# q, k, v in column groups by chunk, scores as row groups into four banks, and the prefix ahead of tile 0

## The chip, the cores and the metric

The kernel runs on eight cores of one Trainium2 chip. Each core has TensorE for matrix products, VectorE, ScalarE and GpSimd for elementwise work, and a SyncE queue that issues the transfers here. Nothing is exchanged between the cores. The metric is the device time of the slowest core, in microseconds; the time of a kernel is the median over its runs.

## The reference

One transformer layer with the norms behind the sums: attention whose scores are masked but not put through a softmax, then a mixture of experts. Four sequences of 2048 tokens, 256 features, one head of 16 that is repeated 16 times ahead of the output projection.

```python
qkv = ids @ qkv_w.T + qkv_b            # 3 * 16 columns
q, k, v = split(qkv, 3)
wei = einsum('btd,bsd->bts', q, k)
wei = where(tril, wei, 0.0)            # causal, no softmax
out_h = einsum('bts,bsd->btd', wei, v)
x1 = layernorm(x + tile(out_h, 16) @ proj_w.T + proj_b)
...
shared = sum over 2 experts of gelu(x1 @ up.T) @ down.T
probs = softmax(x1 @ router_w.T); the 4 largest of 16 are the gates
routed = sum over 16 experts of gate * gelu(x1 @ up.T) @ down.T
out = layernorm(x1 + shared + routed)
```

Since there is no softmax, attention is linear: for a chunk of 128 tokens the earlier tokens act through a 16x16 matrix, the sum of k·vᵀ over all of them (the "state"), and only the chunk's own 128x128 scores need the mask.

## The kernel before, in words

Two cores share a sequence; each owns 1024 tokens, two tiles of 512, each of four chunks of 128. The 1024 tokens that stand ahead in the sequence (the prefix, two loads of 512) are needed only through their state; a factor `follows`, 0 or 1, switches it off on the core that owns the first half. The order of every engine's work is written out by hand at the end of its block; engines meet at semaphores.

Tokens arrive transposed, features on the partitions, as `x_t` and `pre_t`. The front of the kernel is everything ahead of `opening()`:

- `front_qkv(p)` and `project`: for tile p, k, v and q together (48 columns) for two 64-partition blocks of `att[p][QKV_PS]`, alternate chunks in alternate blocks, 256 tokens wide. For tile 0 this goes in two halves, each on its own load (`xt0_in`, `xt_in[0]`), with two warm products between.
- `front_q`, `front_kv`: copies to `q_t` (16 rows and a row of ones, 512 tokens) and `kv_t` (32 rows, 512 tokens), one for each block. For tile 0 VectorE takes k, v and ScalarE takes q; for tile 1 ScalarE takes both.
- `front_tok`: four transpositions of 32 rows give k and v by token (`k_tok`, `v_tok`); `front_scores`: four products with 16 rows into one bank; `front_mask`: VectorE multiplies with `causal`, two chunks at a time.
- `prefix_kv`, `prefix_tok`, `prefix_state`: the same for the prefix, in four column groups (four chunks, 32 output partitions each); eight products with the k of a chunk as weights sum the state into `att[0][STATES]`, five copies side by side, to which `front_ds` adds the tile's own chunks, so that chunk c sees what stands ahead of it.
- `front_within` (masked scores by v) and `front_across` (state by q, four products of 17 rows into four 32-partition groups of `att[p][OUT]`; the row of ones puts a 1 beside each chunk's output, which takes in the bias of the projection), then `front_o` (split into a high and a low part for the fp32r products), `residual` (x transposed back into the banks of the projection) and `front_proj`.
- `proj_heads` (VectorE) and `proj_stack` (TensorE) sum the projection weights over the 16 heads and stack them; `w_hi`, `w_lo` are the result.
- `front_moments`, then centring and scaling: for tile 0 ScalarE does chunks 0, 1 and 3 (`centre`, `scale`, list `BY_ACT`), VectorE does chunk 2. `front_x1t` transposes the normalised tokens, `front_x1` copies them to `x1t_hi`, `front_x1lo` makes the low part.

`opening()` then starts the expert network of tile 0 and slips in tile 0's router and tile 1's projection and norm; `tile(0)` and `tile(1)` are the rest of it: six up products of 512 columns and twelve down products for each of 18 experts. `warm` and `keep` are products with zeros whose result nobody reads. SyncE issues the loads in this order: `kvq`, tile 0 in two halves, the prefix in two, `proj_rout`, tile 1 in two, twelve weight loads.

Of the kernel before, what the change touches and what calls it, by code (L numbers as in the profile page):

```python
# [32 lines left out]
QKV = KV + HS  # L33
BLOCK = 2 * QD
NB = P // BLOCK
# [20 lines left out]
WARM = (9, 2, 4)  # L56
# [3 lines left out]
def build(nc, xt, xt_prefix, kvq, proj_rout, up_t, down_t, out):  # L60
    ctx = ExitStack()
    with ctx:
# [37 lines left out]
        b_kvq, b_pre, follows = (kvq_sb[:, KH * QKV + i:KH * QKV + i + 1] for i in range(3))  # L100
# [5 lines left out]
        q_t, kv_t = sb("q_t", [HS + 1, T]), sb("kv_t", [KV, T])  # L106
# [9 lines left out]
        state = sb("state", [HS + 1, NCH, QD])  # L116
# [19 lines left out]
        acc = [bank(f"acc{i}") for i in range(2)]  # L136
        up_ps = [bank(f"up_ps{i}") for i in range(NUP)]
        m0, m1, m2 = (bank(f"m{i}") for i in range(3))
# [5 lines left out]
        xt0_in = sem("xt0_in")  # L144
# [22 lines left out]
        qkv_ps, tok_ps, ds_ps, scores_ps = sem("qkv_ps"), sem("tok_ps"), sem("ds_ps"), sem("scores_ps")  # L167
# [5 lines left out]
        ones_done, q_done, ohi_done = sem("ones_done"), sem("q_done"), sem("ohi_done")  # L173
# [64 lines left out]
        att = [(m0, m1, up_ps[1], m2, acc[1]), (up_ps[2], acc[1], up_ps[2], up_ps[2], acc[1])]  # L238
        QKV_PS, SCORES, TOKENS, STATES, OUT = 0, 1, 2, 3, 4
        pre_ps = (up_ps[0], up_ps[2])  # L240
        wst_ps_bank = up_ps[1]
        NST = NCH + 1

        proj_at = (((m0, 0), (acc[0], 0), (m2, 0), (up_ps[0], 0)), ((m0, 0), (acc[0], 0), (m2, 0), (acc[1], 0)))
# [15 lines left out]
        def tokens_kv(ps, part):  # L260

            return ps[:, 0:NCH * KV].rearrange("p (c f) -> p c f", c=NCH)[:, :, part * HS:(part + 1) * HS]
# [4 lines left out]

        def block_rows(ps, g, a, b):

            return ps[g * BLOCK + a:g * BLOCK + b, 0:HALF].rearrange("p (c t) -> p c t", c=NCH // NB)  # L270

        def block_tokens(buf, g):

            return buf.rearrange("p (c g t) -> p g c t", c=NCH // NB, g=NB)[:, g]

        @block.sync
        def _(sp):
# [46 lines left out]
        def _(pool):  # L324
# [11 lines left out]
            for buf, value in ((causal[:, :], 1.0), (mhalf[:, :], -0.5), (probs[:, :, :], -1.0), (chosen[:, :, :], -1.0)):  # L336
# [7 lines left out]
                               base=-HS * (QD + 1), pattern=[[0, NCH], [1, QD]], channel_multiplier=QD).then_inc(consts, 1)  # L344
# [29 lines left out]
        def _(act):  # L374
# [5 lines left out]
            def front_q(p):  # L380

                act.wait_ge(qkv_ps, p + 1)
                for g in range(NB):
                    rows = slice(g * BLOCK + KV, g * BLOCK + QKV)
                    act.activation(block_tokens(q_t[0:HS, :], g), block_rows(att[p][QKV_PS], g, KV, QKV), ACT.Identity,
                                   bias=b_kvq[rows, :]).then_inc(q_done, 1)

            def front_kv(p):

                for g in range(NB):  # L390
                    rows = slice(g * BLOCK, g * BLOCK + KV)
                    act.activation(block_tokens(kv_t[:, :], g), block_rows(att[p][QKV_PS], g, 0, KV), ACT.Identity,
                                   bias=b_kvq[rows, :]).then_inc(kv_done, 1)

            def front_tok(p):

                act.wait_ge(tok_ps, p + 1)
                act.activation(k_tok[:, :, :], tokens_kv(att[p][TOKENS], 0), ACT.Copy).then_inc(tok_done, 1)
                act.activation(v_tok[:, p, :, 0:HS], tokens_kv(att[p][TOKENS], 1), ACT.Copy).then_inc(tok_done, 1)
# [90 lines left out]
            act.wait_ge(ones_done, 1)  # L490
            act.wait_ge(kvq_in, 16)
            front_q(0)
            front_tok(0)
# [3 lines left out]
            for i in range(NT):  # L497
                prefix_tok(i)

# [56 lines left out]
        def _(pe):  # L556
# [11 lines left out]
            def x1_ready(p, c):  # L568
# [3 lines left out]
                else:  # L572
                    pe.wait_ge(ln1.done, X1_DVE + c + 1 if p else 1)

            def project(p, c):

                for h in range(KH):
                    for g in range(NB):
                        mm = pe.matmul(att[p][QKV_PS][g * BLOCK:g * BLOCK + QKV, c * P:(c + 1) * P], w_kvq[:, h, 0:QKV],  # L579
                                       x_block(p, h, c * NB + g), start=h == 0, stop=h == KH - 1)  # L580
                return mm

            def front_qkv(p):
# [603 lines left out]
```

## Time and profile before

| what | us |
|---|---|
| median of the runs | 140.68 |
| the three runs | 139.75, 140.68, 141.08 |
| the profiled execution, its time | 139.39 |
| its span (slowest core, core 7) | 137.7 |
| spans of the eight cores | 137.0 to 137.7 |

The span goes from the first to the last instruction of a core; the execution's time also has what lies around it. The profile was taken in one execution, on the slowest core unless another is named. A start time is counted from the start of the core's span. An fp32 matrix product appears as two records, a product of fp32r operands as one, so counts of records and of calls in the code differ.

### The profile page before, as it was taken

To read this page: it belongs to the slowest core of one execution; us is meant where nothing else is said; L and a number is where in the kernel's file an instruction comes from. 1 tells how busy PE (TensorE), PEld (TensorE's weight loads), DVE (VectorE), ACT (ScalarE), POOL (GpSimd) and SP (SyncE) were. 2 spreads that over 40 slices of the span, in tenths; PEclk is the share of its full clock that TensorE was granted. 3 is DMA by queue.
4 is the path that set the end of the run, shared out by engine and by line. 5 is a ranking of instruction groups with operands and counts; after the bars stand their busy time and mean duration, and the time that the engine had idled before them with its cause. 6 is when DMAs were issued, how large, how long until landed. Compare 5 with 4: busy or idle time off the path is not lost.

```text
span 137.7 us, 2419 instructions; the slowest of 8 cores (137.0 to 137.7 us)
## 1 busy us (share of the span) xinstructions
PE 129.8 (94%) x918; PEld 113.9 (83%) x918; DVE 82.7 (60%) x203; ACT 69.5 (51%) x123; POOL 18.7 (14%) x29
## 2 busy tenths in 40 slices
PE   6999999999899999999999999999999999999920
PEld 6877776778788999888889998999889998999920
DVE  2025278898966968752955435679554544545491
ACT  4034598989946445639364543353534444353100
POOL 7000035949200000000000000022000000000040
PEclk9999999999999999999999999999999999999998
DMA  5899999500899800180001378951300000000004
GB/s 93 206 297 310 315 335 331 199 5 10 170 134 294 312 8 0 19 290 0 0 0 38 121 271 279 307 217 48 112 0 0 0 0 0 5 2 0 0 0 152
DMA packets 6363, 16.80 MB, mean 122 GB/s; under 512 B 816, under 2 KB 1840, under 8 KB 6352
## 3 DMA queue, kind: packets, MB, share of 16 engines
q1 hardware_dynamic: 6352, 16.65, 40.4%
q8 instruction: 7, 0.11, 0.3%
q14 instruction: 4, 0.03, 0.1%
HBM read 15.53 MB, written 1.11 MB: 121 GB/s over the span
## 4 chain that ended last, share of the span: by engine, by line
PE 84%; DVE 9%; ACT 2%; issue 1%; POOL 1%; DVEq 0%; POOLq 0%
PE up_ps L749 30%; PE acc L767 19%; PE m L767 17%; PE up_ps L560 4%; PE up_ps L566 2%; DVE ln_stats L904 2%; DVE x_tok L925 1%; PE m L712 1%; DVE up_lo L887 1%; PE m L579 1%; DVE pre_ln L1018 1%; POOL ln_rstd L357 1%; PE m L621 1%; ACT x1t_hi L441 1%; DVE out_tok L925 1%
## 5 line engine op out<-in xcount | busy, mean ns | idle before, releaser
L1027 DVE TENSOR_TENSOR h_lo<-h_gelu,h_hi 128x512 fp32r<-128x512 f32 x36 | 24.7, 689 | 19.5 <-ACT h_hi L473 19.3
L473 ACT ACTIVATE h_hi<-h_gelu 128x512 fp32r<-128x512 f32 x36 | 22.7, 630 | 24.6 <-DVE h_gelu L1036 16.6
L462 ACT ACTIVATE h_gelu<-up_ps 128x512 f32<-128x512 f32 x36 | 21.2, 593 | 21.0 <-PE up_ps L749 20.1
L1036 DVE TENSOR_TENSOR h_gelu<-h_gelu,gates 128x512 f32<-128x512 f32 x32 | 22.0, 689 | 14.5 <-ACT h_gelu L462 13.5
L749 PE MATMUL up_ps<-x1t_hi,up_hi 128*128 128x512 f32 x72 | 28.7, 399 | 0.0
L749 PE MATMUL up_ps<-x1t_hi,up_lo 128*128 128x512 f32 x72 | 28.4, 395 | 0.0
L749 PE MATMUL up_ps<-x1t_lo,up_hi 128*128 128x512 f32 x72 | 22.4, 392 | 0.0
L357 POOL TENSOR_TENSOR ln_rstd<-ln_var_eps,mhalf 128x2 f32<-128x2 f32 (+2 forms) x8 | 6.2, 792 | 111.8 <-DVE ln_var_eps L914 111.8
L767 PE MATMUL acc<-dn_hi,h_hi 128*128 128x256 f32 x72 | 20.4, 283 | 0.5 <-DVE x_tok L925 0.5
L767 PE MATMUL m<-dn_hi,h_lo 128*128 128x256 f32 x72 | 20.4, 283 | 0.0
L767 PE MATMUL m<-dn_lo,h_hi 128*128 128x256 f32 x72 | 20.4, 283 | 0.0
L767 PE MATMUL acc<-dn_lo,h_hi 128*128 128x256 f32 x72 | 20.4, 283 | 0.0
L767 PE MATMUL acc<-dn_hi,h_lo 128*128 128x256 f32 x72 | 20.4, 283 | 0.0
L767 PE MATMUL m<-dn_hi,h_hi 128*128 128x256 f32 x72 | 20.3, 282 | 0.0
L749 PEld LDWEIGHTS up_ps<-x1t_lo,up_hi 128*128 128x128 f32 x72 | 13.4, 188 | 3.1
L749 PEld LDWEIGHTS up_ps<-x1t_hi,up_hi 128*128 128x128 f32 x72 | 13.6, 189 | 2.1 <-POOL up_lo L351 0.2
L749 PEld LDWEIGHTS up_ps<-x1t_hi,up_lo 128*128 128x128 f32 x72 | 13.6, 189 | 1.9
L767 PEld LDWEIGHTS acc<-dn_hi,h_hi 128*128 128x128 f32 x72 | 13.7, 191 | 1.4 <-issue 0.9
L767 PEld LDWEIGHTS m<-dn_hi,h_hi 128*128 128x128 f32 x72 | 13.8, 191 | 0.7
L767 PEld LDWEIGHTS m<-dn_lo,h_hi 128*128 128x128 f32 x72 | 13.8, 191 | 0.6
L767 PEld LDWEIGHTS acc<-dn_lo,h_hi 128*128 128x128 f32 x72 | 13.7, 191 | 0.5
L767 PEld LDWEIGHTS m<-dn_hi,h_lo 128*128 128x128 f32 x72 | 13.8, 191 | 0.0
(164 smaller groups left out, 159.8 us busy)
## 6 DMA issues: line engine op xcount, KB each, us to landing
gates<-gate_dram SPq DMA_DIRECT2D x16, 512.0 KB, 9.2
gates<-up_t SPq DMA_DIRECT2D x5, 384.0 KB, 12.4
gates<-down_t SPq DMA_DIRECT2D x5, 384.0 KB, 13.0
x_t<-xt SPq DMA_DIRECT2D x4, 256.0 KB, 6.5
x_tok<-xt_prefix SPq DMA_DIRECT2D x2, 512.0 KB, 6.7
out<-out_tok SPq DMA_DIRECT2D x3, 256.0 KB, 2.6
h_gelu<-up_t SPq DMA_DIRECT2D x1, 384.0 KB, 8.9
h_gelu<-down_t SPq DMA_DIRECT2D x1, 384.0 KB, 9.4
```

The source lines that it names most:

```text
L357: pool.tensor_tensor(ln.rstd[:, a:b], ln.var_eps[:, a:b], mhalf[:, a:b], ALU.pow)\
L441: act.activation(x1t_hi[:, p, h, :], ps[:, :], ACT.Copy).then_inc(x1hi_done, 1)
L462: act.activation(h_gelu[:, (NE * t + u) % NHG, :], up_ps[u % NUP][:, :], ACT.Gelu).then_inc(gelu_done, 1)
L473: act.activation(h_hi[:, u % RING, :], h_gelu[:, g % NHG, :], ACT.Copy).then_inc(hi_done, 1)
L560: pe.matmul(ps[:, 0:P], of, of, start=True, stop=True)
L566: pe.matmul(ps[:, :], h_hi[:, RING - 1, 0:P], h_hi[:, RING - 1, :], start=True, stop=True)
L749: mm = pe.matmul(up_ps[u % NUP][:, :], w[:, u, h, :], x1t[:, t, h, :], start=n == h == 0 and w is up_hi, stop=n == 1 and h == KH - 1)
L767: mm = pe.matmul(summed_up(t, c), a[:, u % RING, tokens[c]], b[:, u, :], start=u == n == place == 0, stop=u == NE - 1 and n == 2 and last)
L904: dve.bn_stats(ln.stats[:, c, :], sums(c)).then_inc(ln.stats_done, 1)
L925: dve.tensor_scalar(dst[:, c, :], sums(c), ln.moments[:, c, 0:1], ln.rstd[:, c:c + 1], ALU.subtract, ALU.mult).then_inc(ln.done, 1)
L1027: dve.tensor_tensor(h_lo[:, u % RING, :], h_gelu[:, (NE * t + u) % NHG, :], h_hi[:, u % RING, :].bitcast(F32), ALU.subtract).then_inc(lo_d ...
L1036: dve.tensor_tensor(held, held, gates[:, r, :], ALU.mult)\
```

## The change

q, k and v are made chunk by chunk in four column groups of 32 partitions: first k and v of the four chunks into one bank, then q (padded to 32 columns with zero weights; a bias of one in the first padded row gives the row of ones) into another. `q_t` and `kv_t` become 128x128, chunk c in partitions 32c to 32c+31, so each takes one copy; one transposition of 128x128 gives k and v by token. The scores of chunk c use partitions 32c to 32c+15 as rows, four row groups; for tile 0 each chunk writes a bank of its own (four neighbouring banks, `quad`, which are then also those of the projection), for tile 1 two banks take two chunks each, the second pair after the first. `state` has 128 partitions with each chunk's 16x16 block on the diagonal, so across is one product; the state is copied in four pieces.

The prefix is loaded ahead of tile 0 and worked on ahead of it on TensorE and ScalarE; four of its eight state products stand behind tile 0's projections. On TensorE tile 1's `front_qkv` moves behind tile 0's `front_proj`; on VectorE `proj_heads` moves ahead of `front_mask(0)`. Tile 1's `front_tok` goes from VectorE to ScalarE, and chunk 3's centring and scaling from ScalarE to VectorE. The number of warm and keep products changes.

```diff
-WARM = (9, 2, 4)
+WARM = 10
 ...
-        q_t, kv_t = sb("q_t", [HS + 1, T]), sb("kv_t", [KV, T])
+        q_t, kv_t = sb("q_t", [P, P]), sb("kv_t", [P, P])
-        state = sb("state", [HS + 1, NCH, QD])
+        state = sb("state", [P, NCH, QD])
 ...
-        BY_ACT = (0, 1, 3)
+        BY_ACT = (0, 1)
 ...
             sp.dma_start(kvq_sb[:, :], kvq).then_inc(kvq_in, 16)
-            for n, half in enumerate((xt0_in, xt_in[0])):
-                sp.dma_start(x_t[:, 0, n], xt[0, n]).then_inc(half, 16)
             for i in range(NT):
                 sp.dma_start(pre_t[:, i, :, :], xt_prefix[i]).then_inc(pre_in[i], 16)
+            for n in range(NB):
+                sp.dma_start(x_t[:, 0, n], xt[0, n]).then_inc(xt_in[0], 16)
 ...
-                act.activation(state[0:HS, :, 0:HS], ps[:, 0:NCH, :], ACT.Copy).then_inc(state_done, 1)
+                for c in range(NCH):
+                    act.activation(state[c * QD:c * QD + HS, c, 0:HS], ps[:, c, :], ACT.Copy).then_inc(state_done, 1)
 ...
             act.wait_ge(b_kept_done, 1)
             for i in range(NT):
                 prefix_kv(i)
-            for i in range(NT):
                 prefix_tok(i)
+            front_q(0)
+            front_tok(0)
 ...
             split(0, 0)
+            front_kv(1)
             front_q(1)
-            front_kv(1)
-            centre(0)
-            centre(1)
-            scale(0)
-            scale(1)
-            centre(3)
-            scale(3)
+            front_tok(1)
+            for c in BY_ACT:
+                centre(c)
+            for c in BY_ACT:
+                scale(c)
 ...
+            def project(p, ps, part):
                 for h in range(KH):
+                    for c in range(NCH):
+                        mm = pe.matmul(ps[heads_at[c], 0:P], w_kvq[:, h, part * QD:(part + 1) * QD], x_block(p, h, c),
+                                       start=h == 0, stop=h == KH - 1)
                 return mm
             def front_qkv(p):
+                pe.wait_ge(xt_in[p], 32)
+                if p == 1:
+                    pe.wait_ge(wst_split, 1)
+                project(p, att[p][KV_PS], 0).then_inc(kv_ps, 1)
                 if p == 0:
+                    pe.wait_ge(pre_kv_done, 1)
                 else:
+                    pe.wait_ge(state_done, NCH)
+                    pe.wait_ge(before_done, 1)
+                project(p, att[p][Q_PS], 1).then_inc(q_ps, 1)
 ...
+                def product(ps, place, c):
+                    rows = slice(c * QD, c * QD + HS)
+                    return pe.matmul(ps[:, place * P:(place + 1) * P], kv_t[rows, :], q_t[rows, :], start=True, stop=True)
+                if p == 0:
+                    for c in range(NCH):
+                        mm = product(in_quad[c], 0, c)
+                    mm.then_inc(scores_ps, 1)
+                else:
                     pe.wait_ge(o_split, 1)
+                    for n in range(2):
+                        pe.wait_ge(scores_ps, n + 1)
+                        for i, ps in enumerate(scores1_ps):
+                            mm = product(ps, n, 2 * n + i)
+                        mm.then_inc(scores_ps, 1)
 ...
+                pe.wait_ge(state_done, NCH * (p + 1))
+                pe.wait_ge(q_done, p + 1)
+                pe.matmul(att[p][OUT][:, 0:P], state[:, :, :].rearrange("p c j -> p (c j)"), q_t[:, :],
+                          start=False, stop=True).then_inc(ot_ps, 1)
 ...
                 for c in chunks:
+                    if p == 0:
+                        pe.wait_ge(masked, c // 2 + 1)
 ...
-            front_qkv(0)
-            keep(WARM[2], up_ps[2])
             pe.wait_ge(consts, FIRST_CONSTS)
+            pe.wait_ge(kvq_in, 16)
+            prefix_kv(0)
+            keep(2, m0)
+            prefix_tok(0)
+            prefix_kv(1)
+            prefix_state(0)
+            prefix_tok(1)
+            keep(3, m0)
+            front_qkv(0)
+            prefix_state(1)
             front_tok(0)
             front_scores(0)
-            for i in range(NT):
-                prefix_kv(i)
-            front_within(0)
-            prefix_tok(0)
-            prefix_tok(1)
-            prefix_state(0)
             front_ds(0)
-            prefix_state(1)
             proj_stack()
             residual(0, (0, 1))
+            front_within(0)
             front_across(0)
             residual(0, (2, 3))
+            front_proj(0)
             front_qkv(1)
-            front_proj(0)
-            keep(6, up_ps[1])
             front_tok(1)
+            keep(2, up_ps[1])
             front_scores(1)
+            front_ds(1)
+            pe.wait_ge(q_done, 2)
+            keep(3, m1)
             front_x1t(0, (0, 1))
-            front_ds(1)
+            front_within(1)
             front_x1t(0, (2, 3))
-            front_within(1)
             front_across(1)
             opening()
 ...
+                for c in range(NCH):
+                    dve.tensor_tensor(state[c * QD:c * QD + HS, c, 0:HS], ps[:, c, :], before[:, :], ALU.add)\
+                        .then_inc(state_done, 1)
 ...
             front_kv(0)
+            proj_heads()
             dve.wait_ge(consts, CONSTS)
             front_mask(0)
-            proj_heads()
 ...
-            for i in range(2):
-                front_moments(0, i)
-                negate_means(i)
-            front_tok(1)
-            dve.wait_ge(ln1.rstd_done, NCH)
-            dve.tensor_scalar(x1_tok[:, 0, 2, :], projected(0, 2), ln1.moments[:, 2, 0:1], ln1.rstd[:, 2:3],
-                              ALU.subtract, ALU.mult).then_inc(ln1.done, 1)
+            front_moments(0, 0)
+            negate_means(0)
+            front_moments(0, 1)
             front_mask(1)
+            normalise(ln1, 0, *PAIRS[1], lambda c: projected(0, c), x1_tok[:, 0])
             front_state(1)
```

## Rows read from the trace of the kernel before

**Rows 1.** Stretches, core 7: us, PE, PEld, DVE, ACT, POOL busy, clock, DMA, GB/s

```profile
35.50:130.00 94.50, 94.50 (x619) 86.28 (x620) 57.38 (x112) 46.18 (x76) 1.71 (x2) 1.00 0.32 95
137.00:137.70 0.70, 0.00 (x0) 0.00 (x0) 0.00 (x0) 0.00 (x0) 0.00 (x0) 0.50 0.00 0
```

**Rows 2.** Chain of waits that ended last, core 7: start us, us, what

```profile
15.87 1.01 PE up_ps L579 x16
...
22.09 1.09 ACT x1t_hi L441 x2
```

**Rows 3.** Timeline of the front, core 7: start us, us, engine, line, operation

```profile
1.12 4.21 PE L560 MATMUL up_ps<-v_tok 128*128 128x128 f32 x18 [1.12 <-DVE v_tok L1067]
1.24 0.89 SPq L305 DMA_DIRECT2D x_t<-xt  x2
...
2.17 0.90 SPq L307 DMA_DIRECT2D x_tok<-xt_prefix  x2
...
5.26 1.10 PE L579 MATMUL m<-x_t,kvq_sb 128*48 128x128 f32 x8
...
9.43 1.13 PE L656 MATMUL m<-q_t,kv_t 16*128 16x128 f32 x8
...
10.49 1.08 PE L609 MATMUL up_ps<-x_tok,kvq_sb 128*32 128x128 f32 x32
10.68 0.76 DVE L955 TENSOR_TENSOR scores<-m,causal 128x256 f32<-128x256 f32 x2 [1.64 <-PE m L656]
...
11.26 0.83 ACT L404 ACTIVATE pre_kv_t<-up_ps,b_kept,kvq_sb 128x128 f32<-128x128 f32 x2 [1.30 <-PE up_ps L609]
...
11.84 0.64 PE L615 MATMUL up_ps<-ident,pre_kv_t 128*128 128x128 f32 x2
11.91 1.02 DVE L893 TENSOR_REDUCE pre_ln<-out_tok 128x32 f32<-128x512 f32 x1 [0.48 <-DMA out_tok<-proj_rout]
...
12.96 0.23 DVE L899 COPY pre_ln<-pre_ln 128x128 f32<-128x128 f32 x1
...
14.16 0.21 ACT L411 ACTIVATE state<-m 16x64 f32<-16x64 f32 x1 [1.25 <-PE m L621]
...
14.28 0.16 ACT L412 ACTIVATE before<-m 16x16 f32<-16x16 f32 x1
...
15.35 0.28 ACT L435 ACTIVATE o_hi<-acc 128x128 fp32r<-128x128 f32 x1 [0.43 <-PE acc L671]
...
17.37 1.66 PE L566 MATMUL up_ps<-h_hi 128*128 128x512 f32 x6
17.49 0.43 DVE L904 BATCH_NORM_STATS2 ln_stats<-m 128x6 f32<-128x256 f32 x1 [1.54 <-PE up_ps L700]
...
20.11 0.70 POOL L357 TENSOR_TENSOR ln_rstd<-ln_var_eps,mhalf 128x2 f32<-128x2 f32 x1 [0.50 <-DVE ln_var_eps L914]
...
20.78 1.82 POOL L351 TENSOR_TENSOR up_lo<-h_gelu,up_hi 128x768 fp32r<-128x768 f32 x1
20.85 0.54 DVE L1087 TENSOR_SCALAR x_tok<-m,ln_moments,ln_rstd 128x256 f32<-128x256 f32 x1 [0.56 <-POOL ln_rstd L357]
...
22.84 0.47 PE L749 MATMUL up_ps<-x1t_hi,up_hi 128*128 128x512 f32 x1
```

**Rows 4.** Timeline of core 0 in the same execution

```profile
5.58 0.64 PE L579 MATMUL m<-x_t,kvq_sb 128*48 128x128 f32 x8 [0.34 <-DMA x_t<-xt]
...
11.15 1.01 DVE L893 TENSOR_REDUCE pre_ln<-out_tok 128x32 f32<-128x512 f32 x1 [0.29 <-DMA out_tok<-proj_rout]
...
22.27 0.48 PE L749 MATMUL up_ps<-x1t_hi,up_hi 128*128 128x512 f32 x1
```

**Rows 5.** Single transfers, core 7: KB, us from issue to landing

```profile
x_t<-xt SPq DMA_DIRECT2D x1, 256.0 KB, 5.1
...
x_tok<-xt_prefix SPq DMA_DIRECT2D x1, 512.0 KB, 6.1
...
x_tok<-xt_prefix SPq DMA_DIRECT2D x1, 512.0 KB, 7.4
```

More of the change, by code:

```diff
@@ L134, in build @@
         gate_dram = nc.dram_tensor("gate_dram", [NRT, T], F32).ap()
[L136 to L138 removed]
+        quad = ctx.enter_context(nc.psum_tensor("quad", [P, NCH, 512], F32))
+        in_quad = [quad[:, i, :] for i in range(NCH)]
+        m0, m2 = in_quad[0], in_quad[2]
+        acc = [in_quad[1], bank("acc1")]
+        up_ps = [in_quad[3]] + [bank(f"up_ps{i}") for i in range(1, NUP)]
+        m1 = bank("m1")
         logits = m1[:, NCH * LG:NCH * (LG + NRT)].rearrange("p (c j) -> p c j", c=NCH)
@@ L666, in front_across @@
             def front_across(p):
-                pe.wait_ge(state_done, p + 1)
-                pe.wait_ge(q_done, NB * (p + 1))
-                for c in range(NCH):
-                    mm = pe.matmul(att[p][OUT][heads_at[c], 0:P], state[:, c, :], q_t[:, tokens[c]], start=False, stop=True)
-                mm.then_inc(ot_ps, 1)
+                pe.wait_ge(state_done, NCH * (p + 1))
+                pe.wait_ge(q_done, p + 1)
+                pe.matmul(att[p][OUT][:, 0:P], state[:, :, :].rearrange("p c j -> p (c j)"), q_t[:, :],
+                          start=False, stop=True).then_inc(ot_ps, 1)
             def residual(p, chunks):
                 for c in chunks:
-                    if p == 0 and c == 0:
-                        pe.wait_ge(q_done, NB)
-                        pe.wait_ge(kv_done, NB)
-                    elif p == 0 and c == 2:
-                        pe.wait_ge(before_done, 1)
-                    elif p == 0 and c == 3:
-                        pe.wait_ge(pre_kv_done, 1)
-                    elif p == 1 and c in BY_ACT[:2]:
+                    if p == 0:
+                        pe.wait_ge(masked, c // 2 + 1)
+                    elif c in BY_ACT:
                         pe.wait_ge(centred, c + 1)
-                    elif p == 1 and c == 2:
+                    elif c == 2:
                         pe.wait_ge(ln1.done, X1_DVE)
-                    elif p == 1:
+                    else:
                         pe.wait_ge(o_split, 2)
@@ L948, in front_state @@
                 dve.wait_ge(before_done, 1)
-                dve.tensor_tensor(state[0:HS, :, 0:HS], ps[:, 0:NCH, :],
-                                  before[:, :].unsqueeze(1).to_broadcast([HS, NCH, HS]), ALU.add).then_inc(state_done, 1)
+                for c in range(NCH):
+                    dve.tensor_tensor(state[c * QD:c * QD + HS, c, 0:HS], ps[:, c, :], before[:, :], ALU.add)\
+                        .then_inc(state_done, 1)
             def front_mask(p):
-                dve.wait_ge(scores_ps, NCH * (p + 1))
-                for a, b in PAIRS:
-                    dve.tensor_tensor(scores[:, a:b, :],
-                                      att[p][SCORES][:, a * P:b * P].rearrange("p (c t) -> p c t", c=b - a),
-                                      causal[:, :].unsqueeze(1).to_broadcast([P, b - a, P]), ALU.mult).then_inc(masked, 1)
+                dve.wait_ge(scores_ps, 2 * p + 1)
+                for n, (a, b) in enumerate(PAIRS):
+                    if p == 0:
+                        out, ps = scores[:, a:b, :], quad[:, a:b, 0:P]
+                    else:
+                        out = scores[:, n::2, :]
+                        ps = scores1_ps[n][:, 0:2 * P].rearrange("p (c t) -> p c t", c=2)
+                    dve.tensor_tensor(out, ps, causal[:, :].unsqueeze(1).to_broadcast([P, 2, P]), ALU.mult).then_inc(masked, 1)
             def front_o(p):
@@ L1161 @@
     kvq_w, kvq_b = (np.roll(np.asarray(a), -HS, axis=0) for a in (L0_attn_qkv_w, L0_attn_qkv_b))
-    block_b = np.zeros((P,), np.float32)
-    for g in range(NB):
-        block_b[g * BLOCK:g * BLOCK + QKV] = kvq_b
+    pad = QKV - KV - HS
+    kvq_w = np.concatenate([kvq_w, np.zeros((pad, C), np.float32)])
+    ones = np.concatenate([[1.0], np.zeros((pad - 1,))])
     repeated = {
@@ L1175 @@
         own = np.ascontiguousarray(x[seq, half * SHARE:(half + 1) * SHARE])
-        columns = np.stack([block_b, np.tile(kvq_b[:KV], NCH), np.full((P,), half)], axis=1)
+        columns = np.stack([np.tile(kvq_b[:KV], NCH), np.tile(np.concatenate([kvq_b[KV:], ones]), NCH),
+                            np.full((P,), half)], axis=1)
         in_maps.append({"xt": tiles_t(own, HALF).reshape(NT, NB, P, KH, HALF), "xt_prefix": tiles_t(x[seq, :PRE], T),
```

119 lines of the change are left out of this document (38 added, 81 removed).

## The prediction

> **What bounds the kernel now.** I read the table of stretches first: from 35.5 to 130 us TensorE is busy for 94.50 of 94.50 us [rows 1]. That is the expert network, which the change doesn't touch, so the end moves by as much as its start moves. The chain of waits then says what sets that start: the copies x1t_hi at 22.09, with which tile 0's normalised tokens leave the front [rows 2]. Between these and 35.5 stand the router, splits of weights and tile 1's norm, in an order that the change leaves alone, and no wait in that stretch is for a load. So the question is by how much the front (0 to 22.1 us) gets shorter on the core that ends last.
>
> The timeline of the front shows TensorE always at work and yet far from its pace: the sixteen-row score products, eight records in 1.13 us, one behind the other [rows 3], and tile 1's q, k, v (15.87 to 16.88) ahead of tile 0's projection, which could otherwise start with o_lo [rows 2]. Core 0 shows a second thing: its first products take 0.64 us where core 7 needs 1.10 for the same eight, and its expert network starts at 22.27 against 22.84 [rows 3, 4]. Core 7 (core 5 does the same, the other six do as core 0) still had TensorE at the low one of its two levels, 1.2 GHz, after running since 1.12 without a gap.
>
> **Arrival.** The bytes ahead of each place in the queue stay as they are, but for 16 KB more of weights. So the first prefix half should land where tile 0's second half does now, 1.66 + 5.1 = 6.8 us (the two issues fill 0.89 from 1.24 on, so the second starts near 1.66); the second prefix half at 2.17 + 6.1 = 8.3; tile 0 complete at 2.60 + 7.4 = 10.0 (the prefix halves are issued from 2.17 and some 0.43 later) [rows 3, 5]. Tile 0 thus comes 3.2 us later than now, and what it gains has to be won behind that.
>
> **Prefix.** The ten warm products (20 records at 4.21/18 us) end at 5.8 [rows 3]: TensorE then idles for 1 us, which it doesn't now. The sixteen records of a prefix half cost half of 1.08 plus one record's own 0.27, so 0.8 to the signal; the scaled copy 0.46, the transposition 0.35 [rows 3]. The second half goes 8.3, 9.1, 9.55, 9.9, and three fillers of 512 columns (six take 1.66 with their tail, so some 0.23 each) follow it: TensorE is free for tile 0 at 10.55, 0.5 behind the data. All of the prefix but its last four state products then lies under the loads; today all of it stands behind the scores, from 10.49 on [rows 3].
>
> **Tile 0.** k and v: 10.55 + 0.8 = 11.35, q 0.55 behind, 11.9. There is one copy for each instead of two narrow ones: the bounds for one are 0.28 (a plain 128x128 copy) and 0.46 (with bias and scale); I take 0.37 between them, since it has the bias alone, so q is there at 12.3 [rows 3]. The transposition and the four state products that are left fit under this. Scores in four row groups are not in the trace: one behind the other they cost 1.13; at the pace of the prefix's four column groups eight cost 0.24 + 0.27 [rows 3]. I take 0.5, the nearer form: 12.8. The tokens are copied by 12.95, the state products, of the same shape as now, end at 13.4. Then ScalarE copies five pieces of 16x16 instead of two: 0.12 apart as now (14.16, 14.28), the last state piece is in at 14.0; one behind the other at 0.21 it would be 14.3 [rows 3].
>
> Beside this, VectorE now takes the projection's head sums ahead of the mask. On core 7 they can't start before their load (11.91) and end at 13.19; the masks take 0.76, so 13.95 [rows 3]. The mask, then, and not the scores, ends last, and the scores have 0.4 us to spare. Stack, residual and within keep their shapes and end at 14.5. The single across product has 128 rows and costs from 0.32 (one of the two transpositions of this size) to 0.64 (both together); I take 0.4, one product with two records; o is complete at 14.9 against 15.3 now [rows 3]. o_hi (0.28) and o_lo, as long, follow: the projection starts at 15.55. Tile 1's q, k, v no longer stand in front of it, and the statistics, now at 17.49, start at 16.2 [rows 3]. Tile 1's q, k, v have three new waits, for wst_split, state_done and before_done, all in by 14.8; queued behind them are tile 1's transposition and scores and the engines that take these, and they lose nothing.
>
> **Tile 1's front and the way to x1t_hi.** From the first statistics to GpSimd's second power it takes 2.6 us today (17.49 to 20.11): 18.8; the power 0.70: 19.5. Under it VectorE masks tile 1 (0.75). Tile 1's scores come in two pairs, the second waiting for the first: by my count the second is there at 18.65, just in time; what they are later is lost, since VectorE is in order and the normalisation stands behind the mask. VectorE now normalises two chunks itself: twice 0.54, 20.6 [rows 3]. ScalarE, which now copies tile 1's tokens too ahead of centre and scale, has its two chunks at 19.7 and is not last. The last transposition, 0.35, ends at 20.95, and x1t_hi starts there instead of at 22.09. GpSimd's up_lo, 1.82 us behind the power, ends at 21.3; TensorE wants it at 21.7 [rows 2, 3]. It is next in line, but it moves with the statistics.
>
> The sum on core 7: x1t_hi 1.15 us earlier, and all behind it too. What that leaves out is the clock. On a core that rises late, the gap of 1 us falls ahead of the rise. Prefix work at the low level costs 1.10/0.64 = 1.7 times as much [rows 3, 4]: 0.55 on the products, 0.25 on the transposition, up to 0.7 on the fillers, so tile 0 would start up to 1.5 us later, 0.4 of it under the mask's wait; nothing of it if the level has risen by then. Between 0 and 1.1 I take 0.3 as its price on the core that ends last, for the fillers' share is lost only if the low level lasts past 9.9 us. That leaves 0.85 us. The profiled execution took 139.39 us for a span of 137.7 and would become 138.55; the median of the runs is 140.68, 1.3 above it, so the forecast is 140.68 - 0.85 = 139.8.
>
> **Rivals.** *More is won.* If core 7's late load is its own (core 0's head sums start at 11.15 [rows 4]) and no core is late with the clock, the mask is out of the way and the state copies bound o: 0.35 us more than the 1.15, so 1.5 us: 139.2, with 138.5 as its edge if the copies, across and tile 0's arrival come out better by 0.2 each. For it: six of eight cores rose early. Against: the time is that of the worst of eight.
>
> *The row groups don't run side by side.* Then each tile's scores cost 0.6 more. In tile 0 0.4 of it is under the mask, in tile 1 all of it delays mask and normalisation: 0.1 is left of the gain, 140.6. For it: no row shows sixteen-row products of one kind side by side.
>
> *The low level lasts into tile 0.* If the level doesn't rise before tile 0's front is through (13.5 us), some 3.1 us of TensorE's work on the chain (q, k, v, states, transposition, scores) cost 0.7 more of themselves, 2.2 us; 0.4 is under the mask and 1.15 is the gain: 0.65 slower, 141.3.
>
> *Slower: the level stays low, or falls back, until x1t_hi.* Then within, across, projection and tile 1's q, k, v, scores and transpositions (5.3 us of work by the steps above) cost 3.7 us more, about half of it beside other engines' work: 2.2 - 0.4 + 1.9 - 1.15 = 2.5 us slower, 143.2. It decides from the point at which the low level outlasts tile 0's scores on any one core. For it: today TensorE runs from 1.12 on with no gap, and on all eight cores the rise came in such a run; the change puts a gap of 1 us and short waits for ScalarE up to 10 us into it. Against: at the low level the prefix work itself fills those waits, so that TensorE would run from 6.8 on nearly without a gap; and at the end of the kernel the granted clock stands at 0.50 only from 137 us on, long after the stretch that filled TensorE [rows 1], so a gap of 1 us alone brought nothing down there. The Trainium skill (TensorE: Matmul & The Clock Gate, "HAM oscillation — how this bites in real kernels") tells of a kernel whose bursts of products between waits for DMA each started at the low level; by that rule this rival's time would come out. The trace bears it out only in that no core rose other than in an unbroken run.
>
> **How the numbers follow.** Forecast (139.8, from 139.3 to 140.3) 0.46; more is won 0.23; row groups one by one 0.06; low into tile 0 0.14; slower 0.11. A measurement of this kernel can tell about 1%, 1.4 us, from no change. Of the second case 0.18 lies beyond that, of the forecast 0.07: faster 0.25. Slower: the last case and 0.02 of the one before it, 0.13. Within 1%: 0.62. The range leaves out the slower case and little of the others: 138.5 to 141.6.
>
> **What would show it.** In the changed trace: the first prefix products near 6.8 and tile 0's near 10.6, waiting for no load; records of the prefix on each core as long as core 0's now (high level) or as core 7's (low); the scores within 0.5 us; the mask held by the head sums until 13.2; the projection straight behind o_lo near 15.6, ahead of tile 1's q, k, v; x1t_hi at 20.95 and the first down product near 34.3, with 94.5 us behind it as now. I am wrong if x1t_hi starts at 22 or later: then I look first at the level of the clock between 7 and 14 us, next at the landing of tile 0, then at VectorE's order around tile 1's mask. I am wrong in another way if x1t_hi comes early and the first down product doesn't: then something in the opening waits for a load or for GpSimd.

## The result and the profile after

The changed kernel takes 142.49 us (median of 4 runs, 142.32 to 142.88) against 140.88 us for the kernel before on the same chip (4 runs, 139.75 to 141.31): a ratio of 1.0135 with an interval of 1.0084 to 1.0186 (estimated from the single runs, so not the quotient of the two medians), 1.6 us slower. I had forecast 139.8 and a range to 141.6, so the prediction was wrong, in its sign too. In every series below, medians and ratios leave out executions that took over 1.5% more than the quickest of the same kernel, or in which one half of the chip ran slower than the other at a lower granted clock.

The profiled execution took 142.32 us, its longest span is 140.6. The cores differ widely (first to last instruction, mean granted clock):

```profile
core 0: 137.1 us, clock 0.997
...
core 5: 140.6 us, clock 0.986
```

Core 5 ends last. Its stretch of the expert network and the first product of it (table of stretches with the columns of rows 1, then the timeline with those of rows 3):

```profile
38.50:133.00 94.50, 94.48 (x619) 86.31 (x620) 57.40 (x112) 46.23 (x76) 1.71 (x2) 1.00 0.30 94
```

```profile
25.11 0.60 ACT L432 ACTIVATE x1t_hi<-m 128x512 fp32r<-128x512 f32 x1 [2.19 <-PE m L699]
...
38.52 0.36 PE L754 MATMUL quad<-dn_hi,h_hi 128*128 128x256 f32 x1 [0.44 <-DVE x_tok L916]
```

The network is as long and as full as in [rows 1]; it starts 3.0 us later, just as much later as x1t_hi does (25.11, against 22.09 in [rows 2]), and the profiled execution is 2.9 us longer (142.32 against 139.39). The medians differ by less, 1.6, because the profiled execution of before was quicker than each of its four runs above. So the loss is all in the front. The chain of waits of core 5 there:

```profile
1.25 6.50 DMA x_tok<-xt_prefix
...
7.88 1.08 PE up_ps L592 x16
8.96 1.15 PE quad L553 x2
...
10.33 1.01 PE up_ps L592 x16
11.34 1.05 PE m L604 x8
...
12.79 1.23 PE quad L553 x3
14.03 0.57 PE acc L566 x16
```

One transfer, the first prefix half, lands at 7.75, and from there on the chain is TensorE's work almost without a break: prefix (L592, L604) with five fillers (L553), then tile 0 (L566) and on. The same on TensorE's timeline, first on core 5 and then on core 0, the quickest core:

```profile
1.12 4.63 PE L547 MATMUL up_ps<-v_tok 128*128 128x128 f32 x20 [1.12 <-DVE v_tok L1053]
7.88 1.08 PE L592 MATMUL up_ps<-x_tok,kvq_sb 128*32 128x128 f32 x16 [2.13 <-DMA x_tok<-xt_prefix]
...
10.26 1.08 PE L592 MATMUL up_ps<-x_tok,kvq_sb 128*32 128x128 f32 x16
...
13.96 0.64 PE L566 MATMUL acc<-x_t,kvq_sb 128*32 128x128 f32 x16
```

```profile
6.68 0.64 PE L592 MATMUL up_ps<-x_tok,kvq_sb 128*32 128x128 f32 x16 [0.92 <-DMA x_tok<-xt_prefix]
...
8.21 0.64 PE L592 MATMUL up_ps<-x_tok,kvq_sb 128*32 128x128 f32 x16
...
10.40 0.64 PE L566 MATMUL acc<-x_t,kvq_sb 128*32 128x128 f32 x16
...
12.20 0.50 PE L636 MATMUL quad<-q_t,kv_t 16*128 16x128 f32 x8
12.85 0.76 DVE L943 TENSOR_TENSOR scores<-quad,causal 128x256 f32<-128x256 f32 x2 [0.21 <-PE quad L636]
...
14.27 0.49 PE L662 MATMUL acc<-q_t,state 128*128 128x128 f32 x2
...
15.45 0.39 PE L686 MATMUL quad<-w_hi,o_hi 32*128 32x256 f32 x4 [0.26 <-DVE o_lo L948]
...
16.13 0.76 DVE L895 BATCH_NORM_STATS2 ln_stats<-quad 128x6 f32<-128x256 f32 x2 [0.74 <-PE quad L686]
...
18.76 0.71 POOL L352 TENSOR_TENSOR ln_rstd<-ln_var_eps,mhalf 128x2 f32<-128x2 f32 x1 [0.50 <-DVE ln_var_eps L905]
...
19.63 0.99 DVE L916 TENSOR_SCALAR x_tok<-quad,ln_moments,ln_rstd 128x256 f32<-128x256 f32 x2
20.62 0.43 PE L656 MATMUL acc<-scores,v_tok 128*32 128x128 f32 x8
20.98 0.33 PE L699 MATMUL m<-ident,x_tok 128*128 128x128 f32 x1
...
21.56 0.60 ACT L432 ACTIVATE x1t_hi<-m 128x512 fp32r<-128x512 f32 x1 [2.19 <-PE m L699]
```

Three things are to be seen. The warm products end near 5.75 (5.4 on core 7) and TensorE then waits for the first prefix half, 0.79 to 2.13 us by core. Behind that gap the sixteen prefix products take 0.64 us on core 0 and 1.08 on core 5, close to the ratio of 0.64 and 1.10 that eight products showed at the high and the low level in [rows 3, 4]; core 5 is at the high level only from 13.96. And even core 0, high all along, copies x1t_hi at 21.56, no earlier than before (21.52).

Four cores (1, 4, 6, 7) show something that no core showed in the profiled execution of the kernel before: the level fell back while TensorE worked. Timeline and stretches of core 4:

```profile
7.35 0.64 PE L592 MATMUL up_ps<-x_tok,kvq_sb 128*32 128x128 f32 x16 [1.84 <-DMA x_tok<-xt_prefix]
```

```profile
5.50:6.50 1.00, 0.01 (x1) 0.00 (x0) 0.00 (x0) 0.00 (x0) 0.00 (x0) 1.00 0.79 221
6.50:7.50 1.00, 0.15 (x7) 0.18 (x10) 0.00 (x0) 0.00 (x0) 0.00 (x0) 1.00 0.98 344
7.50:8.50 1.00, 1.00 (x18) 0.52 (x11) 0.00 (x0) 0.38 (x1) 0.00 (x0) 1.00 0.48 164
8.50:9.50 1.00, 1.00 (x14) 0.62 (x17) 0.00 (x0) 0.35 (x2) 0.00 (x0) 0.51 0.94 273
...
11.50:12.50 1.00, 1.00 (x8) 0.54 (x10) 0.00 (x0) 0.28 (x1) 0.00 (x0) 0.78 1.04 352
```

It idled from 5.5 to 7.35, worked at 1.00 (2.4 GHz) until 8.5 and at 0.50 (1.2 GHz) until about 11.9, with TensorE busy for all of the fall. In all, two cores (0, 2) kept the high level, two (3, 5) stayed at the low one until about 10 and 13.9, and four fell back. The length of the gap doesn't sort them: core 3 was low behind the shortest, 0.79 us, core 6 fell behind 1.23 and core 2 kept the high level behind 1.39. Tile 0's products started at 10.40 and 11.13 on the first two, at 11.55 to 13.96 on the other six.

### The profile page after: what moved, and what is told of

Read it like the earlier page. It is cut to its first block, busy times and chain, and to the rows that moved or that the text cites. A ratio compares the mean times of both kernels' runs of the same rounds, so it can differ in the third digit from the quotient of the medians.

```text
span 140.6 us, 2441 instructions; the slowest of 8 cores (137.1 to 140.6 us)
## 1 busy us (share of the span) xinstructions
PE 130.0 (92%) x930; PEld 113.6 (81%) x930; DVE 81.8 (58%) x202; ACT 67.6 (48%) x123; POOL 18.8 (13%) x29
## 3 DMA queue, kind: packets, MB, share of 16 engines
HBM read 15.55 MB, written 1.11 MB: 119 GB/s over the span
## 4 chain that ended last, share of the span: by engine, by line
PE 79%; DVE 9%; DMA 5%; ACT 2%; issue 1%; POOL 1%; DVEq 0%; SPq 0%; POOLq 0%
PE quad L754 22%; PE up_ps L736 20%; PE quad L736 10%; PE acc L754 9%; DMA x_tok<-xt_prefix 5%; PE m L754 4%; PE quad L553 2%; DVE ln_stats L895 2%; PE up_ps L592 1%; DVE x_tok L916 1%; DVE up_lo L878 1%; PE m L604 1%; DVE pre_ln L1004 1%; POOL ln_rstd L352 1%; ACT x1t_hi L432 1%
## 5 line engine op out<-in xcount | busy, mean ns | idle before, releaser
L464 ACT ACTIVATE h_hi<-h_gelu 128x512 fp32r<-128x512 f32 x36 | 22.7, 630 | 24.6 <-DVE h_gelu L1022 18.8
L754 PE MATMUL quad<-dn_hi,h_hi 128*128 128x256 f32 x90 | 25.4, 282 | 0.4 <-DVE x_tok L916 0.4
L754 PE MATMUL quad<-dn_hi,h_lo 128*128 128x256 f32 x90 | 25.5, 283 | 0.0
L754 PE MATMUL quad<-dn_lo,h_hi 128*128 128x256 f32 x90 | 25.5, 283 | 0.0
L736 PE MATMUL up_ps<-x1t_hi,up_hi 128*128 128x512 f32 x48 | 19.0, 396 | 0.0
L754 PEld LDWEIGHTS quad<-dn_hi,h_hi 128*128 128x128 f32 x90 | 17.2, 191 | 2.0 <-issue 0.8
L754 PEld LDWEIGHTS quad<-dn_lo,h_hi 128*128 128x128 f32 x90 | 17.2, 191 | 1.1
L754 PEld LDWEIGHTS quad<-dn_hi,h_lo 128*128 128x128 f32 x90 | 17.2, 191 | 0.0
L754 PE MATMUL acc<-dn_hi,h_hi 128*128 128x256 f32 x36 | 10.2, 283 | 0.0
L754 PE MATMUL acc<-dn_lo,h_hi 128*128 128x256 f32 x36 | 10.2, 283 | 0.0
L754 PE MATMUL acc<-dn_hi,h_lo 128*128 128x256 f32 x36 | 10.2, 283 | 0.0
```

What stands on the lines that cost most here:

```text
L464: act.activation(h_hi[:, u % RING, :], h_gelu[:, g % NHG, :], ACT.Copy).then_inc(hi_done, 1)
L736: mm = pe.matmul(up_ps[u % NUP][:, :], w[:, u, h, :], x1t[:, t, h, :], start=n == h == 0 and w is up_hi, stop=n == 1 and h == KH - 1)
L754: mm = pe.matmul(summed_up(t, c), a[:, u % RING, tokens[c]], b[:, u, :], start=u == n == place == 0, stop=u == NE - 1 and n == 2 and last)
```

## The experiments

Theory: the gap ahead of the first prefix half costs the level of TensorE's clock, and this is the whole loss. Rivals: the order (prefix ahead of tile 0) is later by itself; the new forms (column groups, four banks, one across product) or the fillers cost time. "Ratio" is to the kernel before in the same series; e1 to e4 ran in one series, e5 to e7 in a second, e8 and e9 in a third.

**e1_warm15: close the gap in the changed kernel.**

```
-    WARM = 10
+    WARM = 15
```

> The changed kernel with 15 warm products in place of 10, so that TensorE runs until 7.4 to 8.1 us and the gap ahead of the first prefix load is filled. Theory 1 (the gap keeps or brings the clock to its low level, and the core that is worst then starts tile 0 at 13 to 14 us instead of 10.4): every core is at the high level from 7 us on, tile 0's products start at 10.4 to 11 on all cores, spans as on core 0 of the changed kernel (137.1): 139.3 us, from 138.8 to 140.0. Theory 2 (the loads come too late, whatever the clock): no change against the changed kernel, 142.3 us.

140.87 us (10 runs, 140.07 to 141.32), ratio 1.0017 [0.9972, 1.0062]: 1.6 us of the loss is gone, and the kernel is level with before; the 139.3 that the theory led to (140.0 at most) is missed. All eight cores had the high level from the first prefix products on. Core 1 was the last:

```profile
8.18 0.65 PE L592 MATMUL up_ps<-x_tok,kvq_sb 128*32 128x128 f32 x16 [0.91 <-DMA x_tok<-xt_prefix]
...
11.89 0.65 PE L566 MATMUL acc<-x_t,kvq_sb 128*32 128x128 f32 x16
...
13.70 0.50 PE L636 MATMUL quad<-q_t,kv_t 16*128 16x128 f32 x8
```

Its x1t_hi came at 23.08. Tile 0 starts 3.7 us behind the first prefix products, as on core 0 above, without waiting for its own load: what stands between is the prefix work.

The edit does two things, more work ahead of the load and a shorter gap, and the traces speak for the first. Gaps of that length are still there with the high level behind them: 1.14 us on core 0 here, 1.61 on core 4 of e4 (below) and 1.75 on core 2 of e8. What counts in the traces is where the rise falls. The records of the warm products start 0.21 us apart at the low level and 0.11 at the high one, and the same 23 records take on cores 4 and 6 of e1:

```profile
2.77 3.42 PE L547 MATMUL up_ps<-v_tok 128*128 128x128 f32 x23
...
2.77 4.77 PE L547 MATMUL up_ps<-v_tok 128*128 128x128 f32 x23
```

So the rise came near 4 us on one core and near 7 on the other. In the changed kernel the last warm record starts at 5.1 to 5.3 us, and only cores 4 and 7 have records at the high level among theirs; on cores 3 and 5 TensorE stopped before any rise. In the profiled executions of the six kernels with 13 to 16 warm products and the new forms (e1, e3, e4, e5, e8, e9) no core starts its first products at the low level and none falls back in the front. That the five products help is shown; that they do so by closing the gap is not.

**e6_old_order_warm10: the gap without the changed order.** e4 (below: the new forms in the old order, tile 0 first) with ten warm products instead of 13.

```
-    WARM = 13
+    WARM = 10
```

> As e4_old_order, with 10 warm products instead of 13: TensorE idles from 5.1 or 5.8 us until tile 0 has landed at 6.5 to 7.5, as it does in the changed kernel ahead of the prefix. Theory 1 (the gap is what costs, in whatever order): some cores start their products at the low level or fall to it, the worst core loses 1 to 2 us: 141.2 us, from 140.7 to 142. Rival (only the prefix ahead of tile 0 costs): as e4_old_order, 139.8 us.

142.36 us (4 runs, 141.68 to 143.43), ratio 1.0156 [1.0054, 1.0258], where e4 (in the first series) has 139.76 and 0.9948 [0.9909, 0.9988]: 2.6 us for three warm products. Cores 1, 4 and 5 ran their first products in 1.08 to 1.11 us. Core 7 ran them in 0.65 and fell later, at 11.86, behind a second gap, before the prefix; timeline and stretches:

```profile
6.69 0.65 PE L568 MATMUL acc<-x_t,kvq_sb 128*32 128x128 f32 x16 [1.22 <-DMA x_t<-xt]
...
11.60 0.89 PE L592 MATMUL up_ps<-x_tok,kvq_sb 128*32 128x128 f32 x16 [2.17 <-DMA x_tok<-xt_prefix]
12.86 1.08 PE L592 MATMUL up_ps<-x_tok,kvq_sb 128*32 128x128 f32 x16 [0.38 <-DMA x_tok<-xt_prefix]
```

```profile
10.00:12.00 2.00, 0.40 (x12) 0.40 (x16) 0.33 (x1) 0.00 (x0) 0.00 (x0) 0.96 0.94 301
12.00:14.00 2.00, 1.62 (x36) 1.00 (x27) 0.45 (x1) 0.46 (x1) 0.00 (x0) 0.50 0.96 305
14.00:18.00 4.00, 3.86 (x35) 3.19 (x28) 0.82 (x3) 1.08 (x4) 0.00 (x0) 0.50 1.02 329
```

That core copied x1t_hi at 26.16, later than any core of the changed kernel. So the loss doesn't need the prefix to come first. An idle stretch alone doesn't bring it either: cores 0, 2 and 3 of e6 idled 1.44 to 1.81 us ahead of tile 0 and kept the high level.

**e2_before_gap: a gap in the kernel before.**

```
-    WARM = (9, 2, 4)
+    WARM = (4, 2, 4)
```

> The kernel before with 4 warm products in place of 9 at its start, so that TensorE idles from 3.0 us until tile 0's first half lands at 4 to 5.5. No load, no other step moves. Theory 1: the level rises late or falls again, tile 0's first eight records take 1.1 us on most cores, the front gets 1 to 2 us longer on the worst core: 142 us, from 141.4 to 143. Theory 2 (only arrival counts): as the kernel before, 140.9 us.

Four runs, from 141.34 to 144.40; the ratio, 1.0111 [0.9933, 1.0288], rests on two of them (141.34 and 142.63), so as a time this is inconclusive. The trace, of the execution of 144.26 us, says more: all eight cores ran the first eight products in 1.09 to 1.10 us, where six of them had 0.64 to 0.75 before (core 0 in [rows 4]). Here too the edit takes away work as well as opening a gap. Core 1:

```profile
5.41 1.09 PE L579 MATMUL m<-x_t,kvq_sb 128*48 128x128 f32 x8 [2.22 <-DMA x_t<-xt]
...
7.59 1.10 PE L579 MATMUL m<-x_t,kvq_sb 128*48 128x128 f32 x8
```

**e4_old_order: the new forms in the old order**, with 13 warm products, since tile 0 lands earlier. Against the changed kernel, on SyncE's queue, TensorE (ScalarE's copies follow the same order) and VectorE:

```
+for n in range(NB):
+    sp.dma_start(x_t[:, 0, n], xt[0, n]).then_inc(xt_in[0], 16)
 for i in range(NT):
     sp.dma_start(pre_t[:, i, :, :], xt_prefix[i]).then_inc(pre_in[i], 16)
-for n in range(NB):
-    sp.dma_start(x_t[:, 0, n], xt[0, n]).then_inc(xt_in[0], 16)
...
-prefix_kv(0)
-keep(2, m0)
-prefix_tok(0)
-prefix_kv(1)
-prefix_state(0)
-prefix_tok(1)
-keep(3, m0)
 front_qkv(0)
-prefix_state(1)
+keep(4, m0)
 front_tok(0)
 front_scores(0)
+for i in range(NT):
+    prefix_kv(i)
+front_within(0)
+prefix_tok(0)
+prefix_tok(1)
+prefix_state(0)
+prefix_state(1)
 front_ds(0)
 proj_stack()
 residual(0, (0, 1))
-front_within(0)
...
-proj_heads()
 front_mask(0)
+proj_heads()
```

> The changed kernel's forms (column groups, row groups, one across product, one copy each) with the order of the kernel before: tile 0 loaded and worked on ahead of the prefix on SyncE, TensorE and ScalarE, mask ahead of the head sums on VectorE, 13 warm products so that TensorE runs until tile 0 has landed. Theory 1 (the order is harmful only through the gap): the clock is high throughout, the front is bound by the second prefix half (10.0) and the head sums, x1t_hi near 21.2: 139.2 us, as e1_warm15 or 0.3 better. Rival (the forms themselves cost what was lost, through more and smaller copies or bank conflicts): 141.5 to 142.5 us.

139.76 us (10 runs, 139.33 to 139.93), ratio 0.9948 [0.9909, 0.9988]: 1.1 us less than e1 in the same series, both at the high level on every core. That is the price of the order, taken as a whole: the loads, the work behind them on three engines, VectorE's mask ahead of the head sums, and the fillers that go with it. Core 5, the last one:

```profile
9.28 0.50 PE L636 MATMUL quad<-q_t,kv_t 16*128 16x128 f32 x8
...
11.16 0.65 PE L592 MATMUL up_ps<-x_tok,kvq_sb 128*32 128x128 f32 x16 [0.80 <-DMA x_tok<-xt_prefix]
...
22.36 0.60 ACT L432 ACTIVATE x1t_hi<-m 128x512 fp32r<-128x512 f32 x1 [2.19 <-PE m L699]
```

Tile 0's scores are done when the second prefix half lands, and that half is what TensorE now waits for. In this order the last core's wait for it is 0.80 us; in e1 all of tile 0's front stands behind the first prefix half. Core 4 had the longest wait for tile 0, and the high level behind it:

```profile
7.47 0.65 PE L568 MATMUL acc<-x_t,kvq_sb 128*32 128x128 f32 x16 [1.61 <-DMA x_t<-xt]
```

**e8_warm15_tile0_early: prefix first, but tile 0's products ahead of the rest of the prefix.** If e1's remaining loss were only that tile 0 stands behind prefix work, this should take some of it back. Against e1:

```
 prefix_kv(0)
-keep(2, m0); prefix_tok(0)
 prefix_kv(1)
-prefix_state(0); prefix_tok(1); keep(3, m0)
+prefix_tok(0); keep(3, m0)
 front_qkv(0)
+prefix_tok(1); prefix_state(0)
 prefix_state(1)
```

> As e1_warm15 (prefix first, 15 warm products), but on TensorE tile 0's products no longer stand behind the second prefix half's transposition: both prefix halves' products come first, then the first half's transposition, three fillers and tile 0, then the rest of the prefix. In e1_warm15 tile 0 began 3.7 us after the first prefix products on every core but the one with late loads (8.18 to 11.89 on core 1), so on the slow cores it waited for that chain and not for its load. Theory (the chain behind the first prefix load costs the 1.1 us between e1_warm15 and e4_old_order): tile 0 begins near 10.5, 140.0 us. Rival (what follows the prefix, its states behind tile 0 and the head sums, is then as late): 140.9 us, as e1_warm15. Second rival: fewer fillers between the waits, and the clock falls on some core: above 141.5 us.

141.62 us (8 runs, 140.67 to 142.68), ratio 1.0083 [1.0031, 1.0135]: not faster than e1 (in the first series), rather slower, though the two intervals overlap. The clock was high on all cores of the profiled execution. Core 7:

```profile
11.34 0.65 PE L566 MATMUL acc<-x_t,kvq_sb 128*32 128x128 f32 x16 [0.72 <-DMA x_t<-xt]
...
12.61 1.28 PE L604 MATMUL m<-kv_pre 128*16 128x80 f32 x16
...
14.08 0.50 PE L636 MATMUL quad<-q_t,kv_t 16*128 16x128 f32 x8
```

On six cores tile 0's products now wait for tile 0's own load, until 11.34 here, and the prefix state products (1.28 us) come between them and the scores: 2.74 us from q, k, v to scores, against 1.81 in e1. So moving prefix work behind tile 0's products doesn't repair the order: with the prefix sent first, tile 0's load is next to bind.

**e3_warm15_nokeep: are the last fillers in the way?** e1 without them.

```
 front_ds(1)
-pe.wait_ge(q_done, 2)
-keep(3, m1)
 front_x1t(0, (0, 1))
```

> As e1_warm15, without the three filler products (and their wait) that stand ahead of tile 0's transpositions on TensorE. On the undisturbed core 0 of the changed kernel these held the first transpositions back from 19.4 to 20.1 us and so the last ones from 20.9 to 21.5. Theory of the queue: x1t_hi 0.5 us earlier than in e1_warm15, 138.8 us. Rival (the fillers keep the clock up there, or the normalisation by VectorE ends last): 139.3 or more, as e1_warm15.

140.81 us (139.93 to 141.45), ratio 1.0025 [0.9978, 1.0071]: nothing against e1, and the 138.8 expected is missed. In the trace tile 0's products and x1t_hi stand 10.91 us apart instead of 11.16; the transpositions then wait for the normalised tokens. The fillers cost about 0.25.

**e5_old_order_tail: e4 with a shorter way to x1t_hi**, without those fillers and with tile 1's within products behind the last transpositions.

```
-pe.wait_ge(q_done, 2)
-keep(3, m1)
 front_x1t(0, (0, 1))
-front_within(1)
 front_x1t(0, (2, 3))
+front_within(1)
```

> As e4_old_order (the new forms in the old order, 13 warm products), with two edits late in the front on TensorE: the three fillers ahead of tile 0's transpositions are taken out, and tile 1's within products stand behind the last four transpositions instead of ahead of them. In e4_old_order the normalisation by VectorE ended at 21.4 on core 5 and x1t_hi started at 22.36, with the within products and four transpositions between. Theory of the queue: 0.4 us earlier, 139.3 us. Rival (the next in line, GpSimd's up_lo or the normalisation, is as late, or the clock falls without the fillers): 139.8 us or more.

139.57 us (11 runs, 138.73 to 140.80), ratio 0.9974 [0.9929, 1.0018]. Core 1, the last to copy:

```profile
20.15 0.98 DVE L913 TENSOR_SCALAR x_tok<-quad,ln_moments,ln_rstd 128x256 f32<-128x256 f32 x2
...
21.56 0.60 ACT L432 ACTIVATE x1t_hi<-m 128x512 fp32r<-128x512 f32 x1 [1.68 <-PE m L699]
...
21.56 0.43 PE L656 MATMUL acc<-scores,v_tok 128*32 128x128 f32 x8
```

From the end of the normalisation (21.13) to x1t_hi it is now 0.43, where core 0 of the changed kernel had 0.94 (20.62 to 21.56). The latest x1t_hi of the eight cores is 0.8 earlier than in e4 (21.56 against 22.36), the longest span 137.3 against 137.9; the time moves by 0.2, less than its interval, and e4 is of another series.

**e7_before_warm12 and e9_old_order_tail_warm16: is there more to win from warm products?** The kernel before with WARM (12, 2, 4) for (9, 2, 4), and e5 with 16 for 13.

> The kernel before with 12 warm products at its start instead of 9, so that TensorE has no gap until tile 0's first half has landed (5.5 us at the latest); nothing else moves. A control for e4_old_order: if what that kernel wins is the filled gap and not its forms, this one is as fast, 139.7 us, and its time varies as little. If the forms win it, this one stays at 140.7 to 141.2 us. The three more products end at 6.3 to 6.7 us, on most cores later than tile 0's first half, but not later than its second half needs.

> As e5_old_order_tail with 16 warm products instead of 13. In that kernel three cores still waited 0.5 to 0.7 us for tile 0 behind the warm products, and its times went from 138.73 to 140.80. If such waits still bring a late clock now and then, the times draw together and the median falls to 139.3 us; if the spread comes from the landing of the loads, the extra products only delay the cores whose load is early: 139.7 to 140.0 us.

e7: 140.03 us (9 runs), ratio 0.9985 [0.9936, 1.0034]; every core at the high level from its first products on, also cores 5 and 7, which rose late before [rows 3]. But those products now start at 5.35 to 6.54 us instead of 5.25 to 5.60, on five cores straight behind the warm products, so that these are in the way. e9: 139.68 (10 runs), ratio 0.9966 [0.9924, 1.0009], against 139.57 for e5. Neither is told from its parent: more warm products than these kernels have bring nothing.

## Why the prediction was wrong

**What bounds it: right.** The network kept its 94.5 us, and the end moved with x1t_hi (3.0 and 2.9 us).

**The clock: the step that failed.** "Between 0 and 1.1 I take 0.3 as its price": the price is 1.6 us (after against e1), outside the bounds. The 1.3 us that it lacks, the 1.15 us of gain that didn't come (below) and the 0.2 between the two medians of before (140.68 and 140.88) make up the way from 139.8 to 142.49. Three parts of it were wrong.
- *The gap.* I put it at 1 us from one core's landing; it is 0.79 to 2.13: the first prefix products start between 6.55 and 7.88, and the time is that of the worst core.
- *The size.* From the first prefix products to tile 0's, core 5 takes 13.96 - 7.88 = 6.08 and core 0 takes 3.72: 2.36 for the low level, where I had 1.5 at most. I counted 0.55 for the products (measured 2 x 0.44), 0.7 for fillers (five of them: 1.13), 0.25 for the transpositions (0.23), and left the first four state products out (eight records, 1.27 against 0.72). Neighbouring records overlap, so these add up to more than 2.36.
- *The argument* that "a gap of 1 us alone brought nothing down". It rested on the end of the kernel [rows 1], where TensorE comes out of 94 us of work. Here the falls show, and not in the gap but with TensorE at work again: on core 4 some 1.2 us after it resumed, on core 7 of e6 inside the first batch. And on cores 3 and 5 nothing was brought down: they had not risen when the warm products ended, the case that the sum names and prices at 0.3.

**The arrival: failed too, for 1.1 us.** With the clock high (e1) I should have seen the 1.15 us gain; the ratio shows none. On core 1 of e1 the first prefix products start at 8.18 instead of 6.8 and tile 0's at 11.89 instead of 10.55, with all that follows. The landing row that I used [rows 5] is that of one core in one execution. "What it gains has to be won behind that" was the right warning; on the worst core it isn't won: e4, with the same forms and tile 0 first, is 1.1 us better. Even the quickest core of e1, which starts tile 0 at 10.42, copies x1t_hi at 21.58; there it is the last transposition (below) that takes the gain.

**The forms: right in their times, one step beside them wrong.** Scores take 0.50 (0.5 forecast) and run as row groups side by side, against 1.13 [rows 3]; across takes 0.49 with two records (0.4). On core 0, which starts tile 0 at 10.40 (10.55), the projection begins at 15.45 (15.55), the statistics at 16.13 (16.2), GpSimd's second power at 18.76 (18.8), and the normalisation ends at 20.62 (20.6). The head sums didn't hold the mask: it follows the scores by 0.2 on every core that I read. So the agreement is in part luck. On core 0 the mask ended at 13.61, not 13.95, and within stood behind the transpositions of the residual on TensorE until 13.91 instead.

**The last transposition: failed, for 0.6 us.** I had 0.35 from the normalisation's end to x1t_hi; it is 0.94, because tile 1's within products (0.43) stand on TensorE ahead of four transposition records. This alone takes core 0's x1t_hi from 20.95 to 21.56, where it was before. e5 shows the term, 0.43 with the within products moved, though its time doesn't show it beyond the interval.

**The rivals.** "The low level lasts into tile 0" (141.3) has the right cause at the wrong place: tile 0's products ran at the high level on all eight cores, and the time went in the prefix work ahead of them. "The level falls back" (143.2) is what four cores did, but not until x1t_hi: core 4 was up again at about 11.9. I gave the two together a chance of 0.25. The Trainium skill (TensorE: Matmul & The Clock Gate, "HAM oscillation — how this bites in real kernels") tells of bursts that each start at the low level behind waits for DMA, waits longer than the 0.79 to 2.13 us here, so the prediction stretched it when it drew this rival's time from it. The trace agrees in part: cores 3 and 5 started their burst at the low level, but their warm products had not left it; cores 1, 4, 6 and 7 started theirs at the high level and fell within it; cores 0 and 2 kept it.

**Left open.** Why the level fell back on four cores, behind 1.23 to 2.01 us, and not on core 2, behind 1.39; and what the idle stretch does apart from the work ahead of it, as no edit opens or closes a gap with the same work in front. In some executions of the kernel before, one core has a mean granted clock of 0.963 or 0.964 and a span of 140.5 to 141.7 us, as core 7 of e6 has (0.963, 141.7); they left no trace, so whether the level falls back there too is open. What the new forms are worth by themselves: e4 and e5 against e7 differ by 0.3 to 0.5 us, inside the intervals. Why the same transfer lands 1.3 us apart on different cores was not tried. The best kernels here are e4, whose interval lies below 1, and e5, level with it: the new forms, tile 0 first, 13 warm products.

## What to carry to other kernels

Ahead of a first load, size the filler work for the core whose clock rises last, and read the rise from the records of the fillers themselves: it came between 4 and 7 us on the eight cores of one execution (e1). Five more warm products were worth 1.6 us here, three too few cost 2.6 (e6 against e4, in different series), and more than enough brought nothing (e7, e9). Before a piece of work is moved ahead of another's load, take its landing from all cores, since everything behind a new head of the chain waits for the worst of them. And in a sum over a stretch that may run at the lower clock, count every record of the stretch, fillers too.

## What the runs showed of the hardware

- The granted clock can fall while TensorE is busy, some time after the idle stretch in front of it: on core 4 the gap ended at 7.35 and the column went from 1.00 to 0.51 at about 8.5.
- The level can rise at the very end of a run of work or in the idle stretch behind it: on cores 0, 1, 2 and 6 of the changed kernel no warm record shows the high level (20 records in 4.63 to 4.64 us, as on cores 3 and 5), and the first prefix products, 0.92 to 2.01 us later, take 0.64 to 0.65.
- The low level at the start of the kernel doesn't show in the clock column. Core 5's stretches read 1.00 from 5.5 to 14.5 while its batches took 1.08 us; only the lengths of the records tell it (1.08 against 0.64 for the same sixteen). A later fall does show, as 0.50.
- One transfer, issued at the same place of the same queue, landed up to 1.3 us apart on the eight cores: in the changed kernel the first prefix products started at 6.55 us on core 3 and at 7.88 on core 5.
